# Six waits and every second copy of a carried maximum left out of VectorE's loop in two graph-attention passes

## What was changed

Six waits of VectorE on semaphores are left out of every group, and `kept_max` becomes one row of 17 columns per head in place of two rows of 9. Column 8 is then both the last of the even half and the carried one of the odd half, so that the copy of the carried maximum is made only where `r == 0`. The other instructions and the other engines' programs stay.

```diff
-        kept_max = take(2 * heads * (GS + 1)).rearrange("p (r h j) -> p r h j", r=2, h=heads)
+        kept_max = take(heads * (2 * GS + 1)).rearrange("p (h j) -> p h j", h=heads)
...
             def select(g, q, t):
-                ge(dve, sums_done[GS - 1], g - RING + 1)
                 nc.vector.tensor_tensor(
...
             def raise_terms(g, q, t):
                 dve.wait_ge(rows_in[q], (t + 1) * 16 * GS)
-                ge(dve, masked_set, 2 * (g - RING + 1))
                 nc.vector.tensor_scalar(lift[:, q], ring[:, q, :, el0:el0 + heads], core.low[:, 1:2], None, ALU.add)\
...
-                    ge(dve, edge_done, s - 2)
                     nc.vector.tensor_copy(known[:, r, :, :, 0:heads].rearrange("p i j h -> p i h j"),
                                           core.er_parts[:, :, 0:heads, cols(gm, GS)])
-                    nc.vector.tensor_copy(kept_max[:, r, :, 0:1], kept_max[:, 1 - r, :, GS:GS + 1])
+                    if r == 0:
+                        nc.vector.tensor_copy(kept_max[:, :, 0:1], kept_max[:, :, 2 * GS:2 * GS + 1])
...
                     dve.wait_ge(dl_in[c % 2], (t * (RING // 2) + c // 2 + 1) * 16)
-                    ge(dve, edge_done, s - 1)
                     nc.vector.tensor_scalar(pick_t[:, c % 2].rearrange("p j e -> p (j e)"), dl_ring[:, c % 2],
...
-                    nc.vector.tensor_tensor(kept_max[:, r, :, 1:GS + 1], part[0], part[1], ALU.add)\
-                        .then_inc(kept_set, 1)
+                    kept = kept_max[:, :, r * GS + 1:(r + 1) * GS + 1]
+                    nc.vector.tensor_tensor(kept, part[0], part[1], ALU.add).then_inc(kept_set, 1)
...
-                    nc.vector.tensor_tensor(drop_a.rearrange("p j h -> p h j"), kept_max[:, r, :, 0:GS],
+                    nc.vector.tensor_tensor(drop_a.rearrange("p j h -> p h j"), kept_max[:, :, r * GS:(r + 1) * GS],
...
                     dve.wait_ge(drop_set, s)
-                    ge(dve, scale_set, s - 1)
                     nc.vector.tensor_tensor(drop.rearrange("p j h -> p h j"), drop_a.rearrange("p j h -> p h j"),
-                                            kept_max[:, r, :, 1:GS + 1], ALU.subtract).then_inc(fall_set, 1)
+                                            kept, ALU.subtract).then_inc(fall_set, 1)
...
                     dve.wait_ge(edge_read, s)
-                    ge(dve, weight_set, s - 1)
                     nc.vector.tensor_scalar(gap_c, gap, 30.0, None, ALU.min).then_inc(gap_set, 1)
```

## The program it belongs to

```python
z = (x @ W).reshape(num_nodes, heads, d)
el = jnp.einsum('nhd,hd->nh', z, a_l)
er = jnp.einsum('nhd,hd->nh', z, a_r)
e = el[src] + er[dst]
e = jnp.where(e > 0, e, NEG_SLOPE * e)
m = jax.ops.segment_max(e, dst, num_segments=num_nodes)
ex = jnp.exp(e - m[dst])
s = jax.ops.segment_sum(ex, dst, num_segments=num_nodes)
alpha = ex / s[dst]
msg = z[src] * alpha[:, :, None]
out = jax.ops.segment_sum(msg, dst, num_segments=num_nodes)
```

## Baseline

| what | value |
|---|---|
| time, median of 3 runs | 5658.51 us (5653.59 to 5661.25) |
| profiled execution, its own time | 5661.47 us |
| its span in the profile | 5659.5 us |
| busy over the span: TensorE, VectorE, ScalarE, GpSimd | 3804.1, 3856.7, 2117.0, 3494.1 us |
| 1000 to 1500 us (first pass): VectorE, ScalarE, GpSimd | 428.65, 412.54, 295.65 us of 500 |
| 2000 to 2500 us (second pass): VectorE, ScalarE, GpSimd | 406.69, 299.39, 378.80 us of 500 |

### Profiler output for the unedited kernel

One profiled execution on the slowest core, in us unless ns is written; L12 is line 12 of the kernel. 1 busy time (PEld: TensorE's weight loads), 2 busy tenths in 40 slices (PEclk: granted clock), 3 DMA queues, 4 the chain that ended last, 5 costly groups with the idle time before them and its releaser, 6 DMA issues. The chain is left out here.

```text
span 5659.5 us, 87365 instructions
## 1 busy us (share of the span) xinstructions
PE 3804.1 (67%) x19039; PEld 2687.7 (47%) x19039; DVE 3856.7 (68%) x11085; ACT 2117.0 (37%) x6995; POOL 3494.1 (62%) x3697
## 2 busy tenths in 40 slices
PE   5566666777656777677398666666667566666657
PEld 3455555555434444444245444444445344444445
DVE  6688888888868888888686655555553455555556
ACT  0588888888546555555131000000003000000004
POOL 1566666666157777777331477777771777777762
PEclk7789888888979998999698878878887777777779
DMA  3344444444244444444302533333332333333332
GB/s 99 106 116 118 115 114 115 112 115 115 72 116 131 131 132 132 130 131 131 103 0 58 151 105 105 105 105 105 105 105 70 108 105 104 105 105 105 105 89 94
DMA packets 285943, 603.81 MB, mean 107 GB/s; under 512 B 70680, under 2 KB 143702, under 8 KB 285735
## 3 DMA queue, kind: packets, MB, share of 16 engines
q0 software_dynamic: 169600, 466.20, 30.3%
q1 hardware_dynamic: 95658, 116.40, 6.9%
q10 hardware_dynamic: 20476, 19.28, 1.0%
HBM read 555.40 MB, written 46.21 MB: 106 GB/s over the span
## 5 line engine op out<-in xcount | busy, mean ns | idle before, releaser
L965 POOL DMA_INDIRECT work<-rows_gat,idx_ring x1760 | 1674.1, 951 | 937.0 <-issue 480.1
L1853 POOL DMA_INDIRECT work<-rows_gin,gin_idx x1764 | 1672.6, 948 | 797.1 <-issue 673.1
L1971 PE MATMUL psum<-work,hot 128*128 128x257 f32 (+1 forms) x3528 | 1261.3, 520 | 800.5 <-DMA work<-rows_gin,gin_idx 401.4
L1912 DVE SCALAR_TENSOR_TENSOR arena<-arena,step_same,psum 128x257 f32 (+1 forms) x1764 | 848.8, 481 | 951.5 <-PE psum L1971 735.5
L1971 PEld LDWEIGHTS psum<-work,hot 128*128 128x128 f32 x3528 | 879.5, 264 | 1150.4 <-issue 570.1
L1168 PE MATMUL psum<-arena,hot 128*128 128x258 f32 (+1 forms) x3520 | 1089.9, 438 | 261.1 <-DVE arena L1027 197.8
L1027 DVE SCALAR_TENSOR_TENSOR arena<-arena,psum 128x129 f32 (+1 forms) x2640 | 956.5, 389 | 167.4 <-PE psum L1168 83.5
L1217 ACT ACTIVATE arena<-hot,arena 128x128 f32<-128x128 f32 x2640 | 794.0, 387 | 535.7 <-DVE arena L997 495.2
L1168 PEld LDWEIGHTS psum<-arena,hot 128*128 128x128 f32 x3520 | 655.2, 209 | 559.2 <-DVE arena L1027 322.4
L1240 ACT ACTIVATE arena<-work,arena 128x129 f32<-128x129 f32 (+1 forms) x2640 | 891.7, 425 | 13.0 <-ACT arena L1234 4.7
L1153 PE MATMUL psum<-ident,arena 128*128 128x128 f32 x2640 | 489.2, 342 | 466.1 <-DVE arena L1041 327.1
(11 more groups left out here) (299 smaller groups left out, 3534.1 us busy)
## 6 DMA issues: line engine op xcount, KB each, us to landing
arena<-dl_rows SPq DMA_DIRECT2D x220, 256.0 KB
work<-rows_gin,gin_idx POOLq DMA_INDIRECT x1764, 2.8
work<-rows_gat,idx_ring POOLq DMA_INDIRECT x1760
rows_gat<-work SPq DMA_DIRECT2D x49, 130.0 KB, 1.9
rows_gat<-work SPq DMA_DIRECT2D x49, 129.0 KB, 2.1
rows_gin<-arena ACTq DMA_DIRECT2D x49, 128.5 KB, 3.5
x_rows<-arena ACTq DMA_DIRECT2D x49, 128.0 KB, 2.4
work<-x_rows SPq DMA_DIRECT2D x49, 128.0 KB, 3.5
```

The source lines that it names most:

```text
L965: nc.gpsimd.indirect_dma_start(ring[:, c, j], None, table, bass.IndirectOffsetOnAxis(ap=idx_ring[:, c, j:j + 1], axis=0)).then_inc(rows_in ...
L1853: nc.gpsimd.indirect_dma_start(ring[:, c, j], None, table, bass.IndirectOffsetOnAxis(ap=idx_ring[:, c, j:j + 1], axis=0)).then_inc(rows_in ...
L1912: nc.vector.scalar_tensor_tensor(own, own, same[:, j:j + 1], sums(j), ALU.mult, ALU.add)\
L1971: nc.tensor.matmul(sums(j), pick[:, c % 2, j], ring[:, c, j], start=True, stop=True)\
```

## Timing with the edit

Run time stayed within half a per cent, up by 0.45%.

The changed kernel takes 5684.16 us (median of 6 runs, 5670.39 to 5690.39) against 5657.16 us (6 runs, 5653.59 to 5661.25) for the kernel before: a ratio of 1.0045, with a 95% interval of 1.0033 to 1.0058. It is slower by 27 us. The profiled execution spans 5684.2 us, 24.7 us more than before.

The account below looks back on a forecast made before the run. VectorE was taken to pace the first attention pass and GpSimd's gathers the second. About 6 + 4 + 1 less 2 given back made 9 us saved: 5649.5 us, 0.16% less, with 5630 to 5664 as the range.

Parts of the forecast that it names:

- The change takes neither away: First attention pass: VectorE's idle time, 63.6 us for TensorE's sums and 55.1 us at the loop's turn (2.76 us each), stays.
- The waits for TensorE's sums: First attention pass: part of VectorE's saving is handed to these waits, 2 us given back.
- Slower by a worse turn: Both passes: shorter loop body turns less well, 0.4 us more per turn over 26 turns each, about 5670 us; slower 0.12.
- The copy of the carried maximum: First attention pass, VectorE: leaving it out in every second of 110 groups saves 55 x 0.11 = 6 us at most.
- The six waits: First attention pass, VectorE: removed waits mostly covered; only ahead of L987 some room, 0.04 x 110 = 4 us.
- The way to clearly faster: First pass: each wait costs VectorE's sequencer some 0.03 us, 20 us in all, 5632 us with the copy; over 0.2% faster 0.38.
- The second pass: GpSimd's gathers pace this pass; VectorE's saving is lost in its wait for gathered rows, 92.0 us; 0 to 3 us counted.

## Review

### Why the prediction was wrong

**The main cause.** 5649.5 us was forecast, within 5630 to 5664; the kernel took 5684.16 us. The change shortens VectorE's program by 8 instructions ahead of the first pass's loop and by 19 in it. That moved the loop's closing branch 27 instructions back, to just behind a step of the instruction fetch: instructions come in packets of 8192 bytes on a DMA queue of their own (queue 14), which start 128 instructions apart in the loop. At every turn the branch has to fetch the loop's head again, and now another packet, read as that of the step beyond the loop, which nobody needs, falls into the gap ahead of it: in all 25 turns two packets start between the branch and the first instruction in place of one. The gap at the turn grew from 2.80 to 3.74 us, over 25 turns from 70.0 to 93.5 us. That is 23.5 us of the 31.8 us that the pass became longer. More idle time of VectorE came with it: its waits for TensorE's sums grew by 14.8 us (74.8 to 89.6 us, from 280 to 1560 us), and a new gap, 6.9 us in all, stands ahead of the comparison that builds `pick` in the third group of each turn; the cause of that gap stays open. Against these, VectorE was busy 7.0 us less in the pass. With 101 tiny instructions put into the program of the kernel before, far from the pass, so that its branch stands equally close behind a step, all waits and copies in place, it took 5691.79 us, with a gap of 3.74 us. So the place makes the loss, and not the missing waits or the missing copy.

**"The change takes neither away."** This is the step that failed. The prediction read the 2.76 us at the turn as a constant of the loop, and held it out of the sum. It is neither constant nor necessary: it grew by 23.5 us over the pass, and with 50 tiny instructions ahead of the pass the kernel before took 5552.89 us, 1.9% less than without, and its turns show no gap and no fetch. The waits for TensorE's sums, from which 2 us were to be taken off the saving, grew by 14.8 us. The trace before had the hint. In the second pass, with 231 instructions in its loop, the same turn has no gap and queue 14 is silent (1750 to 2550 us), while in the first pass, with 302, it brings 105 packets in 1000 us, some five a turn. With these packets read beside the gap, the length and place of the loop would have been a term of the sum.

**Slower by a worse turn.** The prediction named the right mechanism as its strongest way to slower, that the shorter loop turns less well because its instructions lie at other places, with 0.4 us more per turn, 5670 us and a chance of 12%. The mechanism was right and the size was not: the gap grew by 0.94 us at 25 turns of the first pass, while the price had 26 turns in each of the two passes, and the second pass has no such gap; the range ended at 5664 us. 0.4 us was a guess with no row behind it, neither of the packets at the turn nor of what one more of them costs.

**The copy of the carried maximum, 0.11 us each (6 us).** Mis-sized. From the copy of the known parts (L1046 before) to the instruction behind the carried maximum's copy (L1051) pass 0.23 us with that copy in the kernel before (805.49 to 805.72) and 0.22 us without it in the changed kernel (817.40 to 817.62), at the turns shown. In the changed kernel moved by 50 instructions it is 0.21 to 0.23 us in groups with the copy and 0.20 to 0.22 us in groups without. In these rows the next instruction starts no later with the copy than without it, give or take 0.01 us, so the copy is worth less than 1 us over 55 groups.

**The six waits: 4 us ahead of L987, the others hidden by longer work.** Nothing of the others shows, as forecast. The one ahead of L987, the comparison that builds `pick`, is nearly hidden too: the start there follows 0.15 us after that of the instruction ahead of it in place of 0.16 us, worth about 1 us. The way to clearly faster, 0.03 us for each wait or 20 us in the first pass, is not borne out: the kernels of before and after, each moved by 50 instructions so that neither fetches at its turns, took 5552.89 and 5552.59 us, with first passes of 1154.8 and 1152.4 us. The intervals are some 14 us to each side, so a few us can't be told from nothing.

**The second pass, 0 to 3 us, since VectorE's savings go into its wait for gathered rows.** The mechanism stands: VectorE waits for these rows 80 times in 800 us, 92.0 us before and 96.5 us after. The pass, from its first to its last reduction, takes 1099.7 us before and 1096.2 us after; but the kernel before moved by 101 instructions takes 1096.4 us there, so these 3.5 us can't be put down to the change.

**How the place acts.** Beside the two kernels, four more were measured, in which 27, 50 or 101 tiny instructions move the loop of 302 or 283 instructions. Number VectorE's instructions in the order of the built program, and put the steps near 590, 718, 846 and 974, which is an estimate from where packets start, each taken as about 1 us late. Then loops at 576 to 877, 568 to 850 and 677 to 978 touch four steps and fetch in every turn; those at 595 to 877, 618 to 900 and 626 to 927 touch three and fetch in none. The Trainium skill, "Runtime: NRT & Kernel Launch", section "Instruction fetch mechanics", says that a taken branch whose target is outside the held window forces a fetch before execution goes on; the trace agrees, with 2.80 and 3.74 us. It gives blocks of 16 KiB, or 256 instructions; here the packets have 8192 bytes and come 128 instructions apart, and the measurement decides. That the head's fetch stands in line behind the needless one is read from the packets' times: the one packet in the gap starts 1.0 to 1.3 us behind the branch before (1.6 us at the first turn), while after the first starts at 0.6 to 0.9 us and the second at 1.5 to 2.1 us. The trace doesn't say what a packet holds, and no run separated the two.

### What to carry to other kernels

Before pricing an instruction more or less in a loop, look at whether the loop's turn shows a gap with no releaser and packets on the instruction queue: then the loop's length and place in the program belong to the sum, and may outweigh the instructions themselves. Where a loop touches one step more than its length needs, some idle instructions ahead of it can move it into one step fewer; here 50 of them, in the kernel before, were worth 105 us, some four times what the change lost. A small change to a program is to be compared with the same program moved, lest the place be taken for the change.

### What the runs showed of the hardware

Where the gap at the turn was gone, TensorE's granted clock was higher, although its instructions were the same. Busy time by engine, granted clock, DMA share and GB/s from 500 to 1000 us, first in the kernel before and then in the same kernel moved by 50 instructions:

```profile
500.00:1000.00 500.00, 347.90 (x2408) 267.29 (x2408) 433.02 (x1548) 426.58 (x1503) 326.67 (x344) 0.87 0.42 115
```

```profile
500.00:1000.00 500.00, 349.99 (x2654) 259.88 (x2654) 475.25 (x1705) 470.97 (x1665) 359.19 (x381) 0.95 0.45 126
```

TensorE does 2654 matmuls in nearly the same busy time as 2408, at a mean granted clock of 0.95 of 2.4 GHz in place of 0.87. From 250 us on it waited 320.5 us for VectorE's reductions in the pass before, in 105 times, and 246.9 us in as many in the moved kernel. The pass became 110 us shorter where its gaps were 70.0 us: VectorE's waits for TensorE's sums fell too, from 74.8 to 47.1 us in the stretch of 280 to 1560 us.
